# Issuing two groups of bias tables after the hand-over from the front to the attention phase

## The diff under test

The loads of the tables of head groups 2 and 3 are issued by SyncE in attention A, after the loads of the second group, the gates and two constants, and ahead of `shift(0, 0)`. The front ends without a wait for the last stores of `parts`; it still waits for those of the gates. ScalarE waits for the stores of `parts` before its first exponential in attention A. `parts` is allocated first in the front and `prob` first in attention A, so that `prob`, which ScalarE writes, lies over `parts`.

```diff
+class Front:
+    def __init__(self, load_tables, wait_parts_stored, wait_stored):
+        self.load_tables, self.wait_parts_stored, self.wait_stored = load_tables, wait_parts_stored, wait_stored
...
-    def wait_stored(sp, b):
+    def wait_parts_stored(eng, b):
         for j in range(QK):
-            sp.wait_ge(s_qk_out[j], 16 * (b + 1))
-        sp.wait_ge(s_g_out, G_OUTS * 16 * (b + 1))
+            eng.wait_ge(s_qk_out[j], 16 * (b + 1))
+
+    def wait_gates_stored(eng, b):
+        eng.wait_ge(s_g_out, G_OUTS * 16 * (b + 1))
+
+    def wait_stored(eng, b):
+        wait_parts_stored(eng, b)
+        wait_gates_stored(eng, b)
...
+        parts = sb("parts", [P, QK, 3, N], BF16)        # first tile of the front
         rel = sb("rel", [BUCKETS, H], F32)
...
         zero = rest[0:6 * H, 0]
-        parts = sb("parts", [P, QK, 3, N], BF16)
...
                     if b == 0:
                         load_first_group()
-                        load_tables(1)
-                for hg in range(2, HG):
-                    load_tables(hg)
+                        load_tables(sp, 1)
                 sp.wait_ge(s_rs_in, 16)
-                wait_stored(sp, B - 1)
+                wait_gates_stored(sp, B - 1)
...
+        prob = sb("prob", [P, 2, G, N], F32)            # first tile of the attention
         QA = [early[0] if n == 0 else sb(f"QA{n}", [KT, G, N], BF16) for n in range(4)]
         KA = [early[1] if n == 0 else sb(f"KA{n}", [KT, KG, N], BF16) for n in range(4)]
-        prob = sb("prob", [P, 2, G, N], F32)
...
                     sp.dma_start(OS[:, KE * P:(KE + 1) * P], selectors[1]).then_inc(s_select_in, 16)
+                if not causal:
+                    for hg in range(2, HG):
+                        pending.load_tables(sp, hg)
                 shift(0, 0)
...
+                if not causal:
+                    pending.wait_parts_stored(act, B - 1)
                 visit(act, turn)
```

More of the change, by code:

```diff
@@ L213, in front_a, with load_tables @@
     s_g_out = life.enter_context(nc.semaphore("fa_gate_out"))
-    def wait_stored(sp, b):
+    def wait_parts_stored(eng, b):
         for j in range(QK):
-            sp.wait_ge(s_qk_out[j], 16 * (b + 1))
-        sp.wait_ge(s_g_out, G_OUTS * 16 * (b + 1))
+            eng.wait_ge(s_qk_out[j], 16 * (b + 1))
[4 more added lines that the diff above has]
+        wait_gates_stored(eng, b)
+    bf16_tables_in, f32_tables_in = tables_in
+    def load_tables(sp, hg):
+        heads = slice(hg * G, (hg + 1) * G)
+        for way, dst, landed in ((0, tabsb, bf16_tables_in[hg]), (1, tabs, f32_tables_in[hg])):
+            skewed = skew[way][heads, 0:STRIP * (RELW - 1)].rearrange("h (r w) -> r h w", w=RELW - 1)
+            for first in range(0, P, STRIP):
+                sp.dma_start(dst[first:first + STRIP, heads],
+                             skewed[:, :, P - first:P - first + NEAR]).then_inc(landed, 16)
     with nc.cleanup_on_exit(), ExitStack() as ctx:
@@ L289, in front_a @@
         s_strip = sem("table_strips_stored")
-        bf16_tables_in, f32_tables_in = tables_in
         s_far_out = sem("far_rows_stored")
@@ L341, in store_strips @@
                                      row[:].unsqueeze(1).to_broadcast([H, STRIP, RELW])).then_inc(s_strip, 16)
[L343 to L350, removed]
                 def load_first_group():
@@ L401, in _ @@
                 sp.wait_ge(s_strip, 32)
-                load_tables(0)
+                load_tables(sp, 0)
                 for b in range(B):
@@ L745, in _ @@
                     project_qk(b, 3)
-    return wait_stored
+    return Front(load_tables, wait_parts_stored, wait_stored)
 def attend(nc, tag, B, life, ident, identb, q, k, values, o, inverse, shared, early, pending, far=None, selectors=None):
@@ L1002, in _ @@
                 else:
-                    pending(sp, 0)
+                    pending.wait_stored(sp, 0)
                 for n in range(1, 4):
@@ L1027, in turn @@
                             else:
-                                pending(sp, B - 1)
+                                pending.wait_stored(sp, B - 1)
                         if n > 1:
```

## The program it belongs to

```python
# x: (16, 1024, 256), 16 heads of 16
def attn_a(h):                      # front + attention phase "A"
    q, k, v = heads(h @ Wq.T + bq), heads(h @ Wk.T + bk), heads(h @ Wv.T + bv)
    pos_bias = transpose(rel_embed[buckets], (2, 0, 1))        # (16, 1024, 1024)
    gate_a, gate_b = sigmoid((heads(h) @ gru_W.T + gru_b).reshape(..., 2, 4).sum(-1))
    gate = gate_a * (gate_b * gru_const - 1) + 2
    scores = q @ k.T / 4 + gate * pos_bias
    return (softmax(scores) @ v) @ Wo.T + bo
x = x + attn_a(layernorm(x))
x = x + ffn(layernorm(x))           # int8-quantised 256x256 product
x = x + attn_b(layernorm(x))        # causal, low-rank q/k/v, rope, grouped keys
x = x + ffn(layernorm(x))
```

## Baseline

| | |
|---|---|
| time, median of 3 runs | 1187.54 us (1173.88 to 1199.68) |
| the profiled execution's own time | 1181.02 us |
| its span (slowest core, core 2) | 1179.3 us |
| spans of the 8 cores | 1152.7 to 1179.3 us |
| busy, PE / DVE / ACT / POOL | 934.2 / 888.8 / 506.7 / 399.6 us |
| PE busy from 90 to 110 us | 0 us |
| share of the 16 DMA engines busy, 90 to 120 us | 1.06 to 1.07 |
| DMA share from 140 to 150, from 150 to 160 us | 0.14, 0.01 |

### Its profile

One profiled execution on the slowest core, in us unless ns is written; L12 is line 12 of the kernel. 1 busy time (PEld: TensorE's weight loads), 2 busy tenths in 40 slices (PEclk: granted clock), 3 DMA queues, 4 the chain that ended last, 5 costly groups with the idle time before them and its releaser, 6 DMA issues. The chain is left out here.

```text
span 1179.3 us, 17940 instructions; the slowest of 8 cores (1152.7 to 1179.3 us)
## 1 busy us (share of the span) xinstructions
PE 934.2 (79%) x6828; PEld 380.3 (32%) x6828; DVE 888.8 (75%) x1645; ACT 506.7 (43%) x539; POOL 399.6 (34%) x439
## 2 busy tenths in 40 slices
PE   4880869888998988989897846686799999998742
PEld 2440323333333333333332224342233333332331
DVE  5640999889899998979894458756888888783186
ACT  1540015454455554445556702222156666666411
POOL 4110436556465655456455520012011111111210
PEclk9995879999899999989998966765599999998866
DMA  7599732271614324161213061033402332301121
GB/s 156 54 201 233 120 65 31 41 101 38 99 43 74 50 54 70 38 104 38 48 37 86 3 178 36 27 70 109 70 3 47 47 46 46 46 12 53 60 76 70
DMA packets 64603, 81.94 MB, mean 69 GB/s; under 512 B 21128, under 2 KB 37848, under 8 KB 64292
## 3 DMA queue, kind: packets, MB, share of 16 engines
q1 hardware_dynamic: 60276, 75.93, 34.0%
q10 hardware_dynamic: 3744, 4.59, 1.4%
q0 software_dynamic: 496, 0.26, 0.1%
HBM read 58.86 MB, written 20.72 MB: 67 GB/s over the span
## 5 line engine op out<-in xcount | busy, mean ns | idle before, releaser
L1127 ACT ACTIVATE Aprob<-Asc 128x1024 f32<-128x1024 f32 x256 | 261.3, 1023 | 288.6 <-DVE Asc L1186 287.8
L1139 DVE TENSOR_REDUCE Amx<-Amp 128x1 f32<-128x512 f32 x464 | 305.6, 680 | 22.8 <-PE Amp L1282 16.5
L1086 POOL TENSOR_TENSOR Anear<-Agates,tabs 128x484 f32<-128x484 f32 (+2 forms) x256 | 240.1, 941 | 226.1 <-DVE Asc L1186 197.5
L1139 DVE TENSOR_REDUCE Cmx<-Cmp 128x1 f32<-128x512 f32 (+3 forms) x276 | 174.4, 661 | 41.7 <-PE Cmp L1270 23.9
L1127 ACT ACTIVATE Cprob<-Csc 128x1024 f32<-128x1024 f32 (+4 forms) x176 | 149.8, 871 | 119.9 <-PE Csc L1236 119.7
L1186 DVE TENSOR_TENSOR Asc<-Asc,Anear 128x484 f32<-128x484 f32 (+2 forms) x256 | 153.7, 601 | 42.1 <-PE Asc L1244 27.1
L1276 PE MATMUL Amp<-AKA,AQA 99*128 99x512 bf16 (+9 forms) x528 | 154.9, 339 | 23.4 <-DVE Amx L1139 19.0
L1312 PE MATMUL Aop<-Aprob,values 128*17 128x256 f32 x2048 | 165.2, 398 | 7.9 <-ACT Aprob L1127 7.4
L1244 PE MATMUL Asc<-AQA,AKA 99*128 99x512 bf16 (+9 forms) x528 | 118.8, 329 | 7.8 <-ACT Aprob L1127 7.7
L1060 POOL TENSOR_SCALAR_AFFINE_SELECT Cprob<-Cprob 128x512 f32<-128x512 f32 x64 | 40.6, 634 | 247.2 <-ACT Cprob L1127 247.2
L1282 PE MATMUL Amp<-tabsb,item 128*128 128x306 bf16 (+3 forms) x348 | 103.2, 297 | 0.0
(11 more groups left out here) (219 smaller groups left out, 1036.8 us busy)
## 6 DMA issues: line engine op xcount, KB each, us to landing
Agates<-gate SPq DMA_DIRECT2D x16, 1024.0 KB, 8.5
AQA<-q SPq DMA_DIRECT2D x36, 128.0 KB
AKA<-k SPq DMA_DIRECT2D x36, 128.0 KB
CQA<-q SPq DMA_DIRECT2D x36, 128.0 KB
o<-group_out SPq DMA_DIRECT2D x64, 64.0 KB, 2.2
item<-o SPq DMA_DIRECT2D x4, 1024.0 KB, 5.8
tabs<-skew SPq DMA_DIRECT2D x32, 121.0 KB, 6.7
q<-parts SPq DMA_DIRECT2D x4, 768.0 KB, 11.9
```

What stands on the lines that cost most here:

```text
L1086: pool.tensor_tensor(near[:, u % 2, 0:hi - lo], gates[:, g, lo:hi], tabs[:, hg * G + g, place], ALU.mult).then_inc(s_prod, 1)
L1127: act.activation(prob[:, j % 2, heads[0]:heads[-1] + 1, lo:], score_view(u, heads, lo), ACT.Exp).then_inc(s_exp, 1)
L1139: vec.reduce_max(mx[:, lo // BANK, heads[0]:heads[-1] + 1, i], max_bank(n, u)[:, 0:len(heads) * (hi - lo)].rearrange("p (g c) -> p g c", g ...
```

## Timing with the edit

Change in run time: -1.1%.

The median of 21 runs is 1172.16 us, against 1186.11 us for 21 runs of the kernel before on the same chip. The ratio is 0.9892, with a 95% interval of 0.9857 to 0.9927: 1.1% faster, by 0.0108 x 1186.11 = 12.8 us. The profiled execution took 1169.41 us, its slowest core, core 1, 1167.7 us. Even undisturbed runs of one kernel spread by 1.4 to 1.5%, and the ratio is of undisturbed runs alone, so the start of a stage, read on all eight cores, shows more here than the time.

The account below looks back on a forecast made before the run. SyncE's 32 table issues were taken to hold the front open; the gates' stores would end it next, saving 12 to 13 us: 1187.5 - 12.5 = 1175 us, with 8 chances in 10 for 1162 to 1187 us.

Parts of the forecast that it names:

- What held the hand-over: Front's end before the attention: nothing computes; SyncE's table issues, 95.22 to 116.00 us, hold it open; the block ends 1.4 us later.
- The new end of the front: Front's end after the change: gates stored at about 102 to 105 us, attention starts near 105 instead of 117.4 us.
- Whether it lasts: At the first group's shift: table issues end about 139 us, maxima near 149, so 10 us of slack keep the gain.
- The strongest danger named: In attention A: tables ahead of the shift delay it until some 18 us after the maxima, giving 1193 us; no separate chance.
- The sum: Whole kernel: everything after the front moves forward, 1187.5 - 12.5 = 1175 us.

## Looking back

### Why the prediction was right

**What held the hand-over.** The prediction said that no engine computes there and that SyncE's issuing of 32 table transfers, 20.8 us long, keeps the front open. This is the main cause of the measured gain, and it is shown. The stretch in the kernel before, with the busy time of PE, PEld (TensorE's weight loads), DVE, ACT and POOL and their counts, TensorE's granted clock, the DMA share and GB/s:

```profile
95.00:117.00 22.00, 0.00 (x0) 0.00 (x0) 0.00 (x0) 0.00 (x0) 0.00 (x0) 0.50 1.07 262
```

With the tables moved and the wait for the q and k stores kept, the attention opened at 106.4 us instead of 116.4 us (means of eight cores, one execution each), and the time fell as far as with the whole change (ratio 0.9892, interval 0.9807 to 0.9976). With the wait dropped and the tables kept in the front it opened at 116.2 us, and the time did not change (ratio 1.0011, interval 0.9960 to 1.0061). With both halves it opened at 102.7 us. So 10.0 us belong to the issues alone, nothing to the wait alone, and the other 3.7 us came with the wait once the issues were gone: then the k stores end last, and the gates' store just before them. Within one execution the wait is worth 3.2 us on each core; the remaining 0.5 us are a difference between two executions. The Trainium skill, "DMA: Bandwidth & Descriptors", section "Rules for kernel authors", says that spreading DMAs over several issuing engines buys no bandwidth and saves only sequencer issue time. No run here spread them, but the runs show what issue time can be worth when a block ends with it: 20.8 us of issuing with PE, DVE, ACT and POOL all at 0 busy us from 95 to 117 us, of which moving the issues won 10.0 us.

**The new end of the front.** The prediction took the gates' landing as the next end, 102 to 105 us, and 1.4 us behind it a start near 105 us. The profiled core started at 102.12 us, the cores on average at 102.7. SyncE's last wait in the front is for the gates' store, as forecast, but the start came 2 to 3 us earlier, and the working was rough. It put the landing of the six stores of the gate terms `g` in the kernel before, 6.6 to 13.8 us, behind an issue at 91 us; that gives 98 to 105 us, and 102 as the lower end follows only from near the median, 10.4 us. It also sized the end by these six stores alone. The store that SyncE waits for is a seventh, of `gate` from `group_out`, issued behind them at 91.17 us. In the kernel before it landed 15.7 us after its issue on the profiled core (6.0 to 15.7 us over the cores, mean 12.2), which by the same sum would have given 108 us; in the changed kernel it took 9.7 us on the profiled core (9.3 to 12.7 us, mean 10.5). A store left out and a landing time taken too long partly cancelled, so that the estimate came this close is in part luck. The saving at the start was 13.7 us where 12 to 13 were forecast.

**Whether it lasts.** The prediction said that the issues would fill SyncE's idle time ahead of the shift (the transfer with which SyncE writes the row maxima into the queries), end near 139 us and leave 10 us of slack. They ended at 131.21 us and left 15.1 us, because the 32 issues took 16.1 us in the attention instead of 20.8 and started 3 us earlier than forecast. The new wait on ScalarE was over some 48 us before its first exponential. The first pass of the attention, which finds the row maxima, is VectorE's, and it did not change, as two stretches of 45 us from the start show, in the columns of the line above; first the kernel before, then the changed one:

```profile
117.00:162.00 45.00, 30.71 (x139) 11.05 (x140) 41.76 (x73) 0.00 (x0) 17.67 (x18) 0.84 0.52 83
```

```profile
102.00:147.00 45.00, 31.72 (x140) 11.47 (x141) 41.76 (x73) 0.00 (x0) 17.67 (x18) 0.84 0.80 133
```

VectorE is busy for 41.76 of 45 us in both, with the DMA engines at a share of 0.52 or 0.80. So the first exponential follows the start by 51.0 to 51.2 us on every core, before and after, and its mean moved from 167.5 to 153.9 us, by 13.6. The strongest danger named, that the tables hold the shift back by some 18 us, did not occur: SyncE idled 15.1 us ahead of the shift, and a kernel that leaves the 32 transfers out altogether had the same distance (51.2 us) and no ratio that could be told apart (0.9888, interval 0.9794 to 0.9982, against 0.9892).

**The sum.** The prediction took the whole gain through to the end, 12.5 us, and gave 1175 us; measured were 12.8 us, with an interval of 8.7 to 17.0, and 1172.16 us. On the profiled executions the mean of the last exponential of attention A moved by 10.9 us, 2.7 less than the first. What these 2.7 us are is open. The stretch between the two marks differs from core to core by 19 us in the kernel before (490 to 509 us) and by 22 us in the changed one (489 to 512 us), so 2.7 us between two means of eight cores can't be read as an effect. The moved tables don't explain them: in the changed kernel they had landed at least 6.8 us before the first exponential on every core, and the kernel with its tables still in the front had the longest stretch of all, 505.8 us on average. Nor does TensorE's granted clock, 0.96 as the mean of the cores from 168 to 640 us in both kernels. That the saving in time came within 0.3 us of the forecast is therefore partly luck: the start gained 1.2 us more than 12.5, a part of it was gone again at the end of the attention, and the interval is 8 us wide. The 3.7 us of the dropped wait are seen at the start of the attention only: in the time, the kernel with the wait kept (1172.34 us) can't be told from the one without it.

### What to carry to other kernels

Before a hand-over at which every engine joins, read the list of the engine that only issues transfers: what it issues there counts against the stage as much as arithmetic does, even if the data is wanted much later. Issues can be moved into a stretch in which the same engine waits anyway; here that cost nothing that the traces show. Check from the timeline that they end before that wait does, and that the order keeps what is wanted first ahead of them. Dropping a wait gains only what lies between its end and the next thing that ends, so it is worth nothing until the longer item is out of the way.

### What the runs showed of the hardware

Issuing is not of one price. Right behind the stores the first eight table transfers took 8.44 us to issue on the profiled core before; moved into the attention the same eight took 3.69 us, 0.46 us each. It was so on the other cores: 4.58 to 9.51 us before, 5.99 to 9.78 us with the tables kept in the front and the wait dropped, 3.69 to 3.88 us in the changed kernel. The 4.58 us were on the core whose k stores landed fastest. What held the issues up is not shown.

Stores landed later when table transfers were issued right behind them. As the mean over the cores of each core's median, the last two k stores landed 13.8 us after issue in the kernel before and 12.5 us with the tables kept in the front and the wait dropped; without tables behind them it was 11.2 us in the changed kernel, 11.0 us with the tables moved alone and 10.7 us with the transfers left out. The cores differ by more than that: 6.8 to 16.7 us before, 10.0 to 13.8 us in the changed kernel, and one core, at 6.8 us before, was slower after, at 10.3. So the 1.3 to 3.1 us between the two groups hold for the means alone, and that the tables are their cause is likely but not shown.

Attention A tended to be longer on cores with a lower granted clock. Over the five kernels' profiled executions, the four stretches from first to last exponential of 514 us and more were on cores with a mean clock of 0.93 to 0.95 from 168 to 640 us, the nine under 492 us on cores with 0.96 to 0.99. Which of the two brings about the other is not shown.

A shorter pause did not show in TensorE's clock where it could matter. Its idle time before the first product of the attention fell from 33.31 to 16.82 us, and in both kernels the granted clock was 0.50, the level of 1.2 GHz, in the empty stretch (95 to 117 us, 95 to 102 us) and 0.84 on average in the 45 us after it.
